# One-hots for counting stored in pairs of edges, and 208 groups of tiles in place of 210

**Profiler page.** How to read it: one execution, slowest core, us unless ns; L and a number is a source line. 1 busy time by engine, 2 the same in 40 slices (tenths; PEclk the granted TensorE clock), 3 DMA queues, 4 the chain that set the end, 5 groups by cost and what they waited for, 6 DMA issues and landing times. The chain is left out here.

```text
span 7785.9 us, 190111 instructions
## 1 busy us (share of the span) xinstructions
PE 6560.5 (84%) x42474; PEld 4862.5 (62%) x42475; DVE 5606.4 (72%) x21305; ACT 4284.1 (55%) x12598; POOL 4948.3 (64%) x4940
## 2 busy tenths in 40 slices
PE   8977777777775999999999999997788888888885
PEld 6765565655564777877777777777444444444443
DVE  6777777777776888888888888887555555555555
ACT  0133333333333666666666666654777777777776
POOL 0177777777775666666656666650777777777771
PEclk9978778777777999999999999996898888888887
DMA  4011111111113555555555555574100000010012
GB/s 148 12 37 40 38 38 39 38 38 39 38 38 102 167 167 163 163 162 169 163 162 164 166 165 167 163 161 87 16 14 13 14 14 14 13 14 14 13 14 69
DMA packets 653457, 633.25 MB, mean 81 GB/s; under 512 B 186808, under 2 KB 568351, under 8 KB 653216
## 3 DMA queue, kind: packets, MB, share of 16 engines
q0 software_dynamic: 211328, 358.86, 18.9%
q1 hardware_dynamic: 413664, 246.43, 11.1%
q10 hardware_dynamic: 28224, 25.70, 1.0%
HBM read 540.28 MB, written 90.16 MB: 81 GB/s over the span
## 5 line engine op out<-in xcount | busy, mean ns | idle before, releaser
L799 POOL DMA_INDIRECT attend_kv<-kv_dram,attend_rec x1680 | 1735.9, 1033 | 1157.4 <-PE attend_sum_ps L1082 648.7
L1443 POOL DMA_INDIRECT diffuse_far<-stalks_dram,diffuse_rec x1680 | 1666.7, 992 | 695.8 <-issue 510.1
L591 POOL DMA_INDIRECT records_dram<-sort_rec,sort_row x1564 | 1541.1, 985 | 524.9 <-issue 468.4
L1556 PE MATMUL diffuse_flow_ps<-diffuse_placed,diffuse_dst_hot 128*128 128x392 f32 x3360 | 1638.7, 604 | 232.9 <-DVE diffuse_placed L1519 232.4
L1082 PE MATMUL attend_sum_ps<-attend_kv,attend_hot 128*128 128x272 f32 x3360 | 1129.9, 422 | 109.0 <-DVE attend_kv L932 93.5
L576 ACT ACTIVATE sort_table<-sort_table_ps 128x98 f32<-128x98 f32 x1568 | 399.8, 255 | 1311.4 <-PE sort_table_ps L535 1228.4
L1519 DVE SCALAR_TENSOR_TENSOR diffuse_placed<-all_row,diffuse_of,diffuse_differs 128x392 f32<-128x392 f32 x1680 | 1010.4, 623 | 0.1
L499 PE MATMUL sort_other_ps<-all_ident,sort_src_f 128*128 128x128 f32 x1568 | 580.0, 370 | 456.1 <-DVE sort_junk_r L458 444.9
L953 DVE TENSOR_TENSOR all_sums<-all_sums,attend_sum_ps 128x272 f32 x1680 | 728.4, 434 | 249.0 <-PE attend_sum_ps L1082 240.1
L538 PE MATMUL sort_first_ps<-sort_table,sort_hot_pT 128*128 128x98 f32 x3136 | 866.7, 367 | 0.1
L1556 PEld LDWEIGHTS diffuse_flow_ps<-diffuse_placed,diffuse_dst_hot 128*128 128x128 f32 x3360 | 569.5, 213 | 258.1 <-DVE diffuse_placed L1519 237.6
(11 more groups left out here) (225 smaller groups left out, 14600.9 us busy)
## 6 DMA issues: line engine op xcount, KB each, us to landing
attend_q<-queries_dram SPq DMA_DIRECT2D x1680, 64.0 KB
attend_kv<-kv_dram,attend_rec POOLq DMA_INDIRECT x1680
diffuse_far<-stalks_dram,diffuse_rec POOLq DMA_INDIRECT x1680
records_dram<-count_blank SPq DMA_DIRECT2D x30, 868.0 KB, 18.7
attend_rec<-records_dram SPq DMA_DIRECT2D x210, 124.0 KB
diffuse_rec<-records_dram SPq DMA_DIRECT2D x210, 124.0 KB
records_dram<-sort_rec,sort_row POOLq DMA_INDIRECT x1564
kv_dram<-sort_kv ACTq DMA_DIRECT2D x98, 192.0 KB
```

Of the source, the lines that this page charges most:

```text
L591: nc.gpsimd.indirect_dma_start(rec_dram[:, :], bass.IndirectOffsetOnAxis(ap=row[0:parts, h, j:j + 1], axis=0), rec[0:parts, h, j], None).t ...
L799: nc.gpsimd.indirect_dma_start(kv[:, turn.slot, t, 0:DH + DIM], None, kv_dram[:, :], bass.IndirectOffsetOnAxis(ap=rec[:, turn.slot, t, DST ...
L1443: nc.gpsimd.indirect_dma_start(far[:, turn.slot, t], None, stalks_dram[:, :], bass.IndirectOffsetOnAxis(ap=rec[:, turn.slot, t, DST:DST + ...
L1556: nc.tensor.matmul(flow_ps[:, :, :], dst_hot[:, turn.slot, t], placed[:, t], start=False, stop=False).then_inc(tile_into, 1)
```

**Old kernel.**

- time, median of 3 runs: 7781.73 us (7780.46 to 7795.36)
- profiled execution, its own time: 7787.61 us
- its span: 7785.9 us
- counting stage, first to last matmul: 29.8 to 318.8 us
- adds of the attention walk, first to last: 2467.6 to 5311.1 us
- placements of the diffusion walk, first to last: 5474.9 to 7648.4 us
- TensorE busy, whole span: 6560.5 us (84%)
- VectorE busy, whole span: 5606.4 us (72%)
- mean granted TensorE clock, 0 to 320 us: 1.00
- mean granted TensorE clock, 320 to 2760 us: 0.80
- mean granted TensorE clock, 2760 to 5200 us: 0.98
- mean granted TensorE clock, 5400 to 7600 us: 0.87

**Reference program.**

```python
# layer 0: attention, softmax over the edges of one source node
s, t = src, dst
q, k, v = split(x @ Wqkv + bqkv)                      # 16 heads: 8, 8 and 16 wide
qe = q[s] * 8 ** -0.5 + edge_attr @ Wq_rpe + bq_rpe
ke = k[t] + edge_attr @ Wk_rpe + bk_rpe
compat = einsum('ehd,ehd->eh', qe, ke)
attn = segment_softmax(compat, s)
x = layernorm(x + segment_sum(v[t] * attn, s))
# layer 1: diffusion of 4 numbers a node
x_stalk = x @ W_r + b_r
diff = x_stalk[dst] - x_stalk[src]
out = zeros.at[dst].add(diff).at[src].add(-diff)
x = layernorm(x + gelu(out @ W_o + b_o))
```

**Change tried.** Two things are changed. `row_rep`, `hot_p` and `hot_b` are laid out in pairs of edges: where an element of a one-hot stood 16 elements from the next row of the same edge, it now stands 2 from it, and 8 such pair-planes follow one another. VectorE still makes each one-hot of a chunk with one instruction, and TensorE still takes one edge of a partition for each matmul. The number of groups is no longer rounded up to a multiple of 6: 208 in place of 210, so 1664 tiles in place of 1680. Blank records are stored in 32 transfers of 52 rows a partition in place of 30 of 56, and `walk` loops over 34 - 1 = 33 rounds, as before, and writes out 4 groups after them in place of 6, together with the steps that drain the pipeline.

```diff
 G = 8
-GROUPS = 6 * -(-((E + (P - 1) * NB) // P) // (6 * G))
+GROUPS = -(-((E + (P - 1) * NB) // P) // G)
 ST = G * GROUPS
...
-BLANK = 56
+BLANK = 52
...
-    row_rep = k.sb("row_rep", [P, P, CT], BF16)
-    hot_p = k.sb("hot_p", [P, 2, P, CT], BF16)
-    hot_b = k.sb("hot_b", [P, 2, NB, CT], BF16)
+    PAIR = 2
+    row_rep = k.sb("row_rep", [P, P, PAIR], BF16)
+    hot_p = k.sb("hot_p", [P, 2, CT // PAIR, P, PAIR], BF16)
+    hot_b = k.sb("hot_b", [P, 2, CT // PAIR, NB, PAIR], BF16)
...
-            nc.vector.tensor_copy(row_rep[:, :, :], spread(c["row_bf"][:, :], CT)).then_inc(index_step, 1)
+            nc.vector.tensor_copy(row_rep[:, :, :], spread(c["row_bf"][:, :], PAIR)).then_inc(index_step, 1)
...
-                    nc.vector.tensor_tensor(hot_p[:, h], row_rep[:, :, :],
-                                            over(at_bf[:, bass.ds(g * CT, CT)], P), ALU.is_equal).then_inc(hot_ready, 1)
-                    nc.vector.tensor_tensor(hot_b[:, h], row_rep[:, 0:NB, :],
-                                            over(of_bf[:, bass.ds(g * CT, CT)], NB), ALU.is_equal).then_inc(hot_ready, 1)
+                    for hot, numbers, n in ((hot_p, at_bf, P), (hot_b, of_bf, NB)):
+                        rows = row_rep[:, 0:n, :].unsqueeze(1).to_broadcast([P, CT // PAIR, n, PAIR])
+                        mine = numbers[:, bass.ds(g * CT, CT)].rearrange("p (a b) -> p a b", b=PAIR).unsqueeze(2).to_broadcast([P, CT // PAIR, n, PAIR])
+                        nc.vector.tensor_tensor(hot[:, h], rows, mine, ALU.is_equal).then_inc(hot_ready, 1)
...
-                        last = nc.tensor.matmul(count_ps[:, :], hot_p[:, h, :, j], hot_b[:, h, :, j], start=False, stop=False)
+                        last = nc.tensor.matmul(count_ps[:, :], hot_p[:, h, j // PAIR, :, j % PAIR], hot_b[:, h, j // PAIR, :, j % PAIR], start=False, stop=False)
...
 ROLL = 6
-assert GROUPS % ROLL == 0
...
+    turns = (groups - 2) // ROLL
     for g in range(first, ROLL):
         plain(g)
-    with engine.Fori(1, groups // ROLL - 1) as i:
+    with engine.Fori(1, turns) as i:
         for r in range(ROLL):
             step(Turn(i, r), lambda n: True)
-    for g in range(groups - ROLL, last + 1):
+    for g in range(turns * ROLL, last + 1):
         plain(g)
```

**After the run.** Change in run time: -1.8%.

The kernel took 7643.7 us (median of 4 runs, 7640.5 to 7648.4) against 7781.1 us before (4 runs, 7779.7 to 7795.4): a ratio of 0.982, with a 95% interval of 0.9803 to 0.9837. The forecast was 7643 us.

A forecast was written before the change was run, and what follows sets the result against it. The prediction took TensorE to bound the counting stage, and VectorE after the change. From 7781.7 us it took 91 us for counting and 48 us for the walks, giving 7643 us, range 7620 to 7690.

The forecast's parts named there:

- The counting term: Counting stage: a chunk goes from TensorE's 2.95 us to VectorE's 2.02 us, so 98 chunks lose 91 us.
- The step that failed: Counting matmuls: reading at a step of 2, not 16, elements brings them well under 126 ns, from 184 ns.
- the clock: Counting stage: the granted clock is 1.00, so the clock is not what makes the 184 ns matmuls slow.
- VectorE's pace: Counting comparisons: they keep their pace, 2.02 us a chunk, since every operand still has adjacent elements innermost.
- the strongest way to end slower: Counting: VectorE loses its double rate, 4.04 us a chunk, kernel 7841 us; chance of slower by over 0.2%: 0.05.
- The walks: Attention and diffusion walks: each loses two of 210 groups, at 13.5 and 10.4 us a group, 48 us in all.
- The written-out end: Tail of both walks: four groups and a drain in place of six, same steps, so no cost expected.
- mild failure: Counting stage: a milder VectorE loss, or a matmul near 150 ns, still ends faster, around 7690 us.
- The sort: Sort between counting and the attention walk: untouched, though its granted clock (mean 0.80) may shift a little.

**Why the prediction was right, and where its argument was not.**

**The outcome and its main cause.** The change made the kernel 137 us faster, 7643.7 us for 7781.1. Two thirds of it come from the counting stage. There TensorE made 16 matmuls a chunk at 184 ns each, since each streamed 98 columns that lay 32 bytes apart. With 4 bytes from column to column the 16 matmuls take 1.49 us or less in place of 2.95, VectorE's two comparisons (2.02 us a chunk) become the bound, and the stage falls from 288.7 to 197.3 us. With this layout alone the kernel took 7699.6 us against 7795.5 on the same chip, a ratio of 0.9883, 91 us. The rest comes from two groups of tiles fewer in each of two walks: with that alone the kernel took 7746.7 us against 7795.5, a ratio of 0.9937, 49 us.

**The counting term, right in size.** The forecast expected 91 us from the counting stage, by VectorE's 2.02 us a chunk in place of TensorE's 2.95. It measured 91.4 us. The way to it is worth keeping: once an engine is freed, the stage falls to the next engine's own pace, and that pace could be read in the trace before, in the two chunks ahead of the first wait.

**The step that failed: why a matmul would be fast enough.** The forecast noted that both operands of a matmul are read at a step of 16 elements, and its one piece of evidence that a short step makes a matmul fast came from the weight loads: 95 ns for a packed one in the last walk, 147 ns here. That was the wrong operand. With pairs for the loaded one-hot alone the load did fall to 127 ns, yet a matmul still took 179 ns and the kernel 7782.0 us. With pairs for the streamed one-hot alone a matmul took 96 ns and the kernel 7693.7 us. Loads run beside the matmuls (before, from 60 to 100 us, matmuls were busy for all 40.00 us and loads for 31.84 of them), so a duration of a load says little about the pace. Nor is 95 ns what packing gives in this stage: with every one-hot contiguous a load took 141 ns. After the change it took 142 ns at the median where 16 matmuls took 1.49 us, and 98 ns where they took 0.92 us, so most of the gap from 95 to 147 was not the price of the step. That the sum came out right is luck in this step: the change happens to shorten the streamed operand's step too. Had it touched only `hot_p`, the same argument would have promised 91 us from this stage where 8 came: its matmuls ran from 30.3 to 310.7 us.

**A second weak step: the clock.** The forecast said that the granted clock was 1.00 and so not what made the matmuls slow. The 1.00 of this stretch says nothing. In the kernel after, the first chunks took 1.49 us under a granted clock of 1.00, and then 0.92 us, also under 1.00. The slow pace comes back later together with a granted 0.50, so it is that of the lower level, 1.2 GHz. Even there a matmul with pairs takes 93 ns, and before it took 184. So the lower level alone can't account for the 184, and the step can: with nothing but the streamed one-hot in pairs a matmul took 96 ns. The conclusion stood, for a reason that the forecast didn't have.

**VectorE's pace, right.** The forecast held that comparisons keep their rate with two adjacent elements innermost, and named the loss of that rate as the strongest way to end slower, at 4.04 us a chunk. With pairs the comparison of 2048 elements took 1215 ns (1226 before). With each one-hot contiguous, so that one element of the number repeats along the row, it took 2282 ns, a chunk 3.90 us, and the kernel 82 us more than before. The danger was real and sat one step beyond this change. The Trainium skill, Vector Engine (DVE) Microarchitecture Reference, section 5.1 (performance modes), asks for two-byte types, an innermost step of one and more than one innermost element for two results a cycle. This case's traces agree: with runs of 16, 8, 4 and 2 edges it took 1215 to 1226 ns, and with runs of 1, where the innermost step of the number is 0 and not one, 2282.

**The walks, right.** The forecast took two groups at each walk's mean pace, 2 x (13.5 + 10.4) = 48 us. The traces before and after differ by 28.1 and 20.1 us; the means of seven traces with 210 groups and of two with 208 differ by 29.3 and 21.8 us. One trace of the attention walk can't settle more, since equal walks spread over 20 us. The written-out end showed no cost of its own beyond that spread. (The forecast's mild failure, a matmul that stays near 150 ns, comes to 7680 us by its own terms, 98 x (2.95 - 2.40) = 54 us for the stage, and not to the 7690 that it gave.)

**The sort, right.** It took 2149.1 us before and 2149.2 after, though TensorE came to it from another load.

**What to carry to other kernels.**

Where a matmul reads a slice out of an interleaved layout, look at the byte step of the streamed operand first: up to 8 bytes cost a tenth at most here, 16 or more nearly doubled the matmul, both at the pace at which these stages ran, likely that of the lower clock. Interleave only as deep as the producing engine needs, which for two-byte comparisons on VectorE was a pair. And before you trust a duration as the reason for a pace, ask whether that instruction overlaps the one that sets the pace.

**What the runs showed of the hardware.**

**A border in the step of the streamed operand.** For 98 columns of bf16, in ns a matmul at the pace that the stage began with, by bytes from column to column, the same for both operands: 93 (2 bytes), 93 (4), 102 (8), 181 (16), 184 (32). With the step of the loaded operand alone at 32 bytes, and 4 for the streamed one, it was 96; the other way round it was 179. The Trainium skill, SBUF - State Buffer, the note on SBUF cachelines, has lines of 16 bytes, full bandwidth with at least two hits on a line, and a penalty for each access that goes to a new one. The border between 8 and 16 bytes agrees with that for the stream. The note's figure of how far one can stride for free, 8 bf16 elements, does not agree: at 8 elements, 16 bytes, a matmul took 181 ns. For the load, a step of 32 bytes cost 20 ns of its own duration beside a stream at 32 bytes (147 against 127) and 17 beside one at 4 (medians of 159 and 142), and 3 to 5 ns of the pace.

**A granted clock of 1.00 at the start of a trace is not yet the higher clock.** The windows of the kernel after (stretch; its length; busy us and count of PE, PEld, DVE, ACT, POOL; granted clock; DMA share; GB/s):

```profile
42.00:44.00 2.00, 1.49 (x16) 1.27 (x16) 2.00 (x3) 0.00 (x0) 0.00 (x0) 1.00 1.03 419
44.00:46.00 2.00, 1.49 (x16) 1.27 (x16) 2.00 (x3) 0.00 (x0) 0.00 (x0) 1.00 1.01 413
46.00:48.00 2.00, 0.92 (x16) 0.77 (x16) 2.00 (x3) 0.00 (x0) 0.00 (x0) 1.00 1.01 409
48.00:50.00 2.00, 0.92 (x16) 0.76 (x16) 2.00 (x3) 0.00 (x0) 0.00 (x0) 1.00 1.01 413
50.00:54.00 4.00, 2.33 (x32) 1.96 (x32) 4.00 (x5) 0.00 (x0) 0.00 (x0) 0.80 1.02 414
54.00:58.00 4.00, 2.98 (x32) 2.55 (x32) 4.00 (x5) 0.00 (x0) 0.00 (x0) 0.50 1.02 416
```

The same 16 matmuls take 1.49 us under a shown 1.00, then 0.92 us under 1.00, then 1.49 us under 0.50. The first 1.49 is thus the level of 1.2 GHz before any change of it was recorded. The Trainium skill, TensorE: Matmul & The Clock Gate, "What's actually happening", has half rate as the default that activity releases. The start of this trace agrees. The weight loads of the same stage in the kernel after, in the stretches 42.1 to 43.9 and 46.1 to 47.9 us (count, ns min/median/max, first and last start):

```profile
L239 PEld LDWEIGHTS count_count_ps<-count_hot_b,count_hot_p x16: 102/142/146, 42.2 to 43.3; 128*128 128x128 bf16 x16
```

```profile
L239 PEld LDWEIGHTS count_count_ps<-count_hot_b,count_hot_p x16: 96/98/101, 46.2 to 46.9; 128*128 128x128 bf16 x16
```

The kernel before shows the change of pace too, later: the views of one matmul of the sort, first in the stretch 332 to 337 us, then in 339 to 344 us.

```profile
L499 PE MATMUL sort_other_ps<-all_ident,sort_src_f x6: 421/422/436, 332.1 to 336.7; 128*128 128x128 f32 x6
```

```profile
L499 PE MATMUL sort_other_ps<-all_ident,sort_src_f x6: 275/276/323, 339.1 to 343.4; 128*128 128x128 f32 x6
```

It falls from 422 to 276 ns near 338 us, and the granted clock is shown as 1.00 on both sides. That 422 is the lower level shows in the kernel after, from 316 to 320 us, where the granted clock is given as 0.50:

```profile
L500 PE MATMUL sort_other_ps<-all_ident,sort_src_f x3: 422/422/436, 316.9 to 318.7; 128*128 128x128 f32 x3
```

During counting the pace was the same from the first chunk to the last. It is likely, not shown, that the whole counting stage before ran at 1.2 GHz. If it did, 289 us without a gap between matmuls did not release the higher level, and why is open. So is what a step of 32 bytes costs at 2.4 GHz.

**One execution in which TensorE was slow to the end, and not by the lower level alone.** The kernel with one-hots in runs of 8 took 13244.9 us in its first execution and 7795.7 in its second. From the page of the first (busy tenths of PE, and section 5), and the view of the matmul of the sort shown above:

```profile
PE   8999999899999999999999999999999999999998
...
L1561 PE MATMUL diffuse_flow_ps<-diffuse_placed,diffuse_dst_hot 128*128 128x392 f32 x3360 | 3318.3, 1165 | 4.0 <-DVE diffuse_placed L1524 0.7
...
L504 PE MATMUL sort_other_ps<-all_ident,sort_src_f x1568: 417/539/542, 327.8 to 2607.2; 128*128 128x128 f32 x196
```

The diffusion walk's matmul takes 604 ns on the mean in the kernel before. TensorE was busy for 98% of the span, and the mean granted clock was given as 1.00. A TensorE that stayed at its lower level for 13 ms would be the simple reading, and it does not fit: the sort's matmul took 539 ns at the median here, and 422 at a granted 0.50. The counting matmuls, with their step of 16 bytes, took 181 ns in both executions. What slowed the rest is open. A clock column of 1.00 beside matmuls of about twice the usual length is how this execution could be told.
